# A decoder block on one core: the group loop written out, and the end of cross-attention and the work around the gate in a new order

## The diff under test

The hardware loops become Python loops, so every body stands in the program with constant addresses and wait values. Of the four steps of cross-attention, the last one's sums, reciprocals and products and the third one's turns and values move to the top of the next body; two of the 16 products by the reciprocals (k = 12 and 13) go from GpSimd to VectorE; `add_x(g, 0)` moves ahead of `inverses(g, 2)`; the statistics of the third norm are taken tile by tile as the tiles are finished. Around the gate, TensorE's `up(e, 2)` goes ahead of the turning of the combine weights, and VectorE's first half of unit 1 goes into the gate's chain.

```diff
+    BY_DVE = (XQ * UX - 4, XQ * UX - 3)
+    BY_POOL = [k for k in range(XQ * UX) if k not in BY_DVE]
...
         def run(eng, both):
             both(None, 0)
-            with eng.Fori(0, GROUPS - 1) as e:
+            for e in range(GROUPS - 1):
                 both(e, e + 1)
             both(GROUPS - 1, None)
...
# TensorE, top of the body
                 if e is not None:
+                    turn(e, UX - 2, (0, 1))
+                    project(e, UX - 3)
+                    turn(e, UX - 2, (2, 3))
+                if g is not None:
+                    pe.wait_ge(ctxT_ready, 2 * g + 2)
+                    values_of(g, 0)
+                if e is not None:
+                    values(e, UX - 2)
                     turn(e, UX - 1)
                     project(e, UX - 2)
                 if g is not None:
-                    pe.wait_ge(ctxT_ready, 2 * g + 2)
-                    values_of(g, 0)
+                    values_of(g, 1)
                 if e is not None:
                     values(e, UX - 1)
                 if g is not None:
-                    values_of(g, 1)
+                    values_of(g, 2)
...
# TensorE, around the gate
-                    for n in (5, 6, 7):
+                    moments(g, 5)
+                unit(e, 0)
+                if g is not None:
+                    for n in (6, 7):
                         moments(g, n)
-                unit(e, 0)
-                if g is not None:
                     scores_1(g, 0)
                     scores_1(g, 1)
+                if e is not None:
+                    up(e, 1)
+                if g is not None:
                     scores_2(g, 0)
                     keys_of(g, 1)
                 if e is not None:
-                    up(e, 1)
                     down_to(e, 0)
+                    up(e, 2)
                     wait_free(pe, e, "combS")
...
                     weight(e, 1)
-                for k in (2, 3):
-                    unit(e, k)
+                    down_to(e, 1)
+                    weight(e, 2)
+                unit(e, 3)
...
# TensorE, cross-attention
-                    for u in range(UX + 1):
+                    for u in range(UX):
+                        if u >= 2:
+                            turn(g, u - 2)
                         if u + 1 < UX:
                             scores(g, u + 1)
+                        if u >= 3:
+                            project(g, u - 3)
                         if u >= 2:
                             values(g, u - 2)
-                        if 1 <= u < UX:
-                            turn(g, u - 1)
-                        if u >= 3:
-                            project(g, u - 3)
...
# ScalarE, cross-attention (its drain and the gate follow TensorE's order)
-                    for u in range(UX + 1):
+                    for u in range(UX):
                         for q in range(XQ):
-                            if u < UX:
-                                exp_x(g, XQ * u + q)
+                            if u >= 2:
+                                PT_moved(g, XQ * (u - 2) + q)
                             if q == 0 and u >= 3:
                                 O_moved(g, u - 3)
-                            if u >= 2:
-                                PT_moved(g, XQ * (u - 2) + q)
-                    O_moved(g, UX - 2)
+                            exp_x(g, XQ * u + q)
...
# VectorE, in the gate's chain, after the first of two top picks
+                        hidden_3(e, 1)
...
# VectorE, new
+            def normalise_x(g):
+
+                for n, k in enumerate(BY_DVE):
+                    dve.wait_ge(rx_ready, 2 * UX * g + k // 2 + 1)
+                    V.tensor_tensor(pr[k % PR], pr[k % PR],
+                                    rx[:, k // XQ % 2, k % XQ].unsqueeze(2).to_broadcast([P, HALF, S]),
+                                    ALU.mult).then_inc(pd_ready, 1)
+
+            def stats_e(e, u):
+
+                dve.wait_ge(xattn_added, UX * e + u + 1)
+                for t in (2 * u, 2 * u + 1):
+                    V.bn_stats(stats["e"][:, t, :], xe[:, t, :])
...
             def both(e, g):
                 links["a"] = links["e"] = 0
                 if e is not None:
+                    inverses(e, UX - 1, "e")
+                    normalise_x(e)
                     add_x(e, UX - 3)
+                    for u in range(UX - 2):
+                        stats_e(e, u)
...
                 if e is not None:
                     add_x(e, UX - 2)
+                    stats_e(e, UX - 2)
...
-                    norm(e, "e", xe, var3_ready)
+                    norm(e, "e", xe, var3_ready, T - 2)
...
                 if g is not None:
-                    for u in range(UX + 1):
-                        if u < UX:
-                            maxima(g, u)
+                    for u in range(UX):
+                        maxima(g, u)
                         if u == 0:
                             result(e, 1)
-                        if u:
+                        else:
+                            if u == UX - 1:
+                                add_x(g, 0)
                             inverses(g, u - 1)
-                        if u == UX - 1:
-                            add_x(g, 0)
```

More of the change, by code:

```diff
@@ L50, in decoder_block @@
     o_v = out.rearrange("(g b) s d -> g (b s) d", b=GB).rearrange("g (t p) d -> g p t d", p=P)
-    att = ["ctxT_0", "ctxT_1", "V_0", "V_1", "xnT1_0", "xnT1_1", "V_2", "V_3", "KT_0"]
+    att = ["ctxT_0", "ctxT_1", "V_0", "V_1", "V_2", "xnT1_0", "xnT1_1", "V_3", "KT_0"]
     att += [f"M_{n}" for n in range(8)]
@@ L221, in decoder_block @@
         Qx_ready, mx_ready, dx_ready, pr_ready = sem("Qx_ready"), sem("mx_ready"), sem("dx_ready"), sem("pr_ready")
-        rx_ready, pn_ready, pT_ready = sem("rx_ready"), sem("pn_ready"), sem("pT_ready")
+        rx_ready, pn_ready, pd_ready, pT_ready = sem("rx_ready"), sem("pn_ready"), sem("pd_ready"), sem("pT_ready")
         On_ready, xattn_added = sem("On_ready"), sem("xattn_added")
@@ L229, in decoder_block @@
         vec_a, vec_e = sem("vec_a"), sem("vec_e")
-        LINKS_A, LINKS_E = 40, 28
+        LINKS_A, LINKS_E = 38, 30
         read = {"gate": (dg_ready, 1, 0), "combS": (combT_ready, 3, 0), "combT_0": (combT_ready, 3, 1),
@@ L328, in _ @@
                 sp.dma_start(w_sb[:, E:E + 2, :], ws.rearrange("d (e i) -> d e i", i=EI)).then_inc(loaded_e, 16)
-            with sp.Fori(1, GROUPS) as g:
+            for g in range(1, GROUPS):
                 sp.wait_ge(xr_ready, g)
-                sp.dma_start(xin[:], x_v[bass.ds(g, 1)].rearrange("a p t d -> (a p) t d")).then_inc(x_loaded, 16)
+                sp.dma_start(xin[:], x_v[g]).then_inc(x_loaded, 16)
                 sp.wait_ge(ctxT_ready, 2 * g)
-                sp.dma_start(cin[:], c_v[bass.ds(g, 1)].rearrange("a p t d -> (a p) t d")).then_inc(c_loaded, 16)
+                sp.dma_start(cin[:], c_v[g]).then_inc(c_loaded, 16)
         @block.gpsimd
@@ L386, in store @@
                 pool.wait_ge(out_ready, CHUNKS * e + c + 1)
-                dst = o_v[e] if isinstance(e, int) else o_v[bass.ds(e, 1)].rearrange("a p t d -> (a p) t d")
-                pool.dma_start(dst[:, QT * c:QT * c + QT, :], xo[:, QT * c:QT * c + QT, :]).then_inc(stored, 16)
+                pool.dma_start(o_v[e][:, QT * c:QT * c + QT, :], xo[:, QT * c:QT * c + QT, :]).then_inc(stored, 16)
             def both(e, g):
@@ L420, in both @@
                         u, q = k // XQ, k % XQ
+                        if k in BY_DVE:
+                            continue
                         pool.wait_ge(rx_ready, 2 * UX * g + k // 2 + 1)
@@ L607, in scores, with turn @@
                                 last.then_inc(fulled(name), 1)
-            def turn(g, u):
-                for q in range(XQ):
+            def turn(g, u, quads=range(XQ)):
+                for q in quads:
                     k = XQ * u + q
@@ L614, in turn @@
                     wait_free(pe, g, name)
-                    pe.wait_ge(pn_ready, XQ * UX * g + k + 1)
+                    if k in BY_DVE:
+                        pe.wait_ge(pd_ready, 2 * g + BY_DVE.index(k) + 1)
+                    else:
+                        pe.wait_ge(pn_ready, len(BY_POOL) * g + BY_POOL.index(k) + 1)
                     src = pr[k % PR].rearrange("p h s -> p (h s)")
@@ L677, in both @@
                 if e is not None:
-                    turn(e, UX - 1)
-                    project(e, UX - 2)
+                    turn(e, UX - 2, (0, 1))
+                    project(e, UX - 3)
+                    turn(e, UX - 2, (2, 3))
                 if g is not None:
@@ L683, in both @@
                 if e is not None:
+                    values(e, UX - 2)
+                    turn(e, UX - 1)
+                    project(e, UX - 2)
+                if g is not None:
+                    values_of(g, 1)
+                if e is not None:
                     values(e, UX - 1)
                 if g is not None:
```

(59 more changed lines are left out.)

## The program it belongs to

```python
x = x + agent_attention(layernorm(x), Wqkv, Wo, bo)   # 16 heads of 64, 8 pooled agents per head
# cross-attention: 16 heads of 8
Q, K, V = split(layernorm(x) @ Wq.T), split(ctx @ Wk.T), split(ctx @ Wv.T)
attn = softmax(Q @ K^T / sqrt(8) + causal)
x = x + concat(attn @ V) @ Wo.T
# feed-forward
xf = layernorm(x)
scores = softmax(xf @ gate_w.T)                        # 16 experts in 4 groups of 4
...                                                    # + gate_b; best 2 groups by their top 2, best 2 experts
combine = sum(one_hot(idx) * weights)                  # weights: the scores without gate_b
h = silu(xf @ We1 + be1) * (xf @ We3 + be3)            # per expert, 64 wide
y = sum_e combine_e * (h_e @ We2_e + be2_e)
z = silu(xf @ ws1 + bs1) * (xf @ ws3 + bs3) @ ws2 + bs2
x = x + y + z
```

## Baseline

| | |
|---|---|
| median of 3 runs (lowest to highest) | 1203.6 us (1200.0 to 1203.84) |
| profiled execution: its time, its span | 1206.25 us, 1204.3 us |
| mean granted TensorE clock | 0.918 |
| busy: TensorE matmuls, weight loads | 980.4 us (81%), 777.9 us (65%) |
| busy: VectorE, ScalarE, GpSimd | 778.2 us (65%), 578.7 us (48%), 237.2 us (20%) |
| chain that ended last: PE, DVE, issue, POOL, ACT | 48%, 17%, 17%, 9%, 6% |
| a 128x512 product on VectorE (`hT`, line 1135) | 687 ns |
| the same on GpSimd (`PXUT`, line 423) | 1040 ns |

### One profiled run, no edit

How to read it: one execution, slowest core, us unless ns; L and a number is a source line. 1 busy time by engine, 2 the same in 40 slices (tenths; PEclk the granted TensorE clock), 3 DMA queues, 4 the chain that set the end, 5 groups by cost and what they waited for, 6 DMA issues and landing times.

```text
span 1204.3 us, 24165 instructions
## 1 busy us (share of the span) xinstructions
PE 980.4 (81%) x9023; PEld 777.9 (65%) x9069; DVE 778.2 (65%) x1825; ACT 578.7 (48%) x1148; POOL 237.2 (20%) x236
## 2 busy tenths in 40 slices
PE   6656889968898688977899688977899778996677
PEld 5543678747785477845787376855778457874466
DVE  3356766675657767676666857677676766668454
ACT  4434645365444564355553664445643564536222
POOL 6001410043000520014100440005200241004200
PEclk9887889988899898989899898998989898998789
DMA  5300010000100010000100001000100000000000
GB/s 141 76 1 1 2 36 1 10 10 3 36 9 10 2 37 1 10 10 3 36 1 10 10 3 36 10 10 3 37 1 10 10 4 1 1 10 9 1 1 18
DMA packets 28925, 18.64 MB, mean 15 GB/s; under 512 B 7649, under 2 KB 27394, under 8 KB 28802
## 3 DMA queue, kind: packets, MB, share of 16 engines
q1 hardware_dynamic: 26914, 12.48, 3.9%
q0 software_dynamic: 1280, 4.20, 1.1%
q10 hardware_dynamic: 608, 0.27, 0.1%
HBM read 12.62 MB, written 4.19 MB: 14 GB/s over the span
## 4 chain that ended last, share of the span: by engine, by line
PE 48%; DVE 17%; issue 17%; POOL 9%; ACT 6%; SPq 1%; DMA 0%; DVEq 0%; POOLq 0%; ACTq 0%
PE banks L507 8%; PE banks L488 6%; PE banks L668 5%; POOL PXUT L423 5%; PE banks L490 4%; PE banks L489 4%; PE banks L750 2%; POOL KQ L423 2%; DVE stats_a L1036 2%; DVE mx L1183 2%; PE banks L578 2%; DVE lx L1195 2%; PE banks L497 1%; PE banks L708 1%; PE banks L538 1%
## 5 line engine op out<-in xcount | busy, mean ns | idle before, releaser
L855 ACT ACTIVATE sil<-banks,b 128x512 f32<-128x512 f32 x144 | 99.6, 692 | 209.6 <-PE banks L490 207.5
L1131 DVE SCALAR_TENSOR_TENSOR sil<-banks,b,sil 128x512 f32<-128x512 f32 x128 | 95.9, 749 | 102.1 <-ACT sil L855 90.0
L507 PEld LDWEIGHTS banks<-w,hT 128*128 128x128 f32 x1152 | 156.6, 198 | 7.8 <-issue 2.7
L507 PE MATMUL banks<-w,hT 128*128 128x128 f32 x1152 | 156.9, 280 | 3.1 <-DVE hT L1135 0.5
L848 ACT COPY M<-banks 128x512 f32<-128x512 f32 x208 | 125.0, 613 | 32.3 <-PE banks L668 15.5
L388 POOL DMA_DIRECT2D out_x<-xn x16 | 12.9, 809 | 565.6 <-DVE xn L1141 565.6
L423 POOL TENSOR_TENSOR PXUT<-PXUT,rx 128x512 f32<-128x512 f32 x96 | 97.0, 1040 | 126.9 <-DVE rx L1197 126.9
L1135 DVE TENSOR_TENSOR hT<-sil,banks 128x512 f32<-128x512 f32 x128 | 87.9, 687 | 19.1 <-DVE sil L1131 3.3
L618 PE MATMUL banks<-ident,PXUT 128*128 128x128 f32 x384 | 66.2, 311 | 36.7 <-ACT M L848 32.0
L488 PE MATMUL banks<-xnT3l,w1h 128*128 128x512 f32 x144 | 78.0, 542 | 12.7 <-ACT combsT L848 10.3
L618 PEld LDWEIGHTS banks<-ident,PXUT 128*128 128x128 f32 x384 | 46.1, 155 | 58.5 <-POOL PXUT L423 35.4
(11 more groups left out here) (197 smaller groups left out, 2102.4 us busy)
## 6 DMA issues: line engine op xcount, KB each, us to landing
xin<-in_x SPq DMA_DIRECT2D x8, 512.0 KB, 3.9
cin<-in_ctx SPq DMA_DIRECT2D x8, 512.0 KB, 5.0
out_x<-xn POOLq DMA_DIRECT2D x16, 256.0 KB, 2.8
KQ<-in_L_attn_Wqkv SPq DMA_DIRECT2D x3, 512.0 KB, 5.1
KQ<-in_L_ffn_We SPq DMA_DIRECT2D x2, 512.0 KB, 4.6
KQ<-in_L_attn_Wo SPq DMA_DIRECT2D x1, 512.0 KB, 7.7
w<-in_L_ffn_We SPq DMA_DIRECT2D x1, 512.0 KB
woM<-xwT SPq DMA_DIRECT2D x16, 8.0 KB, 1.8
```

What stands on the lines that cost most here:

```text
L507: mm(ps(name)[:, P * t:P * t + P], hT[:, k % 2, P * t:P * t + P], w2[:, pair[k], :], start=(n == 0 and t == 0), stop=False, skip_group_che ...
L855: nc.scalar.activation(sil[:, k % 2, :], ps(f"H1_{k}")[:], ACT.Silu, bias=b1[:, pair[k]:pair[k] + 1]).then_inc(sil_ready, 1)
L1131: V.scalar_tensor_tensor(sil[:, k % 2, :], ps(f"H3_{k}")[:], b3[:, p:p + 1], sil[:, k % 2, :], ALU.add, ALU.mult).then_inc(hid_ready, 1)
```

## A guess before measuring

VectorE was taken to pace cross-attention, TensorE to limit the shortened seam. Seams 39 and 7 us plus gate 16 us make 62, less 8 for TensorE: 54 us off 1203.6, so 1150 us, range 1128 to 1178.

## Timing with the edit

New time over old: 0.968, so faster.

The changed kernel takes 1164.74 us in the median of four runs (1164.65 to 1165.22), the kernel before 1203.72 us beside it. The ratio is 0.968, with an interval of 0.9655 to 0.9705: 39 us less.

The account below looks back on a forecast made before the run.

Parts of the forecast that it names:

- Seam, 6.5 us forecast at each of six back edges: Between two groups: VectorE's 5.00 us wait at add_x(0) and 2.94 us back edge go, less two multiplications; 39 us in all.
- Back edges as a sum of their own: At the loop's back edge: VectorE's 2.94 us idle, put down to issue, goes when the loop is written out.
- Gate, 2 us a body forecast, 16 us in all: Around the combine weights' turning: unit 2's 2.6 us of matmuls fill TensorE's gap, VectorE's new 0.75 us delays; eight bodies.
- Cross-attention itself, "next to nothing": In the cross-attention steps VectorE, busy 7.83 of 8 us, sets the pace; the new order there gains next to nothing.
- TensorE as the limit of the shortened seam, 8 us taken off: In the shortened seam TensorE is nearly full and its order makes waits: 1.2 us off for each of seven seams.
- The two products moved to VectorE, 0.69 us each: At the seam: two multiplications taken from GpSimd add 0.69 us each to VectorE.
- The way to a slower kernel, waits for instructions all along: Written-out program: three 2.9 us instruction stalls in each of nine bodies cost 78 us, time about 1220 us; slower 0.03.

## Review

### Why the prediction came out within its range, and 15 us too low

**Outcome.** Forecast were 1150 us (1128 to 1178); measured are 1164.7 us against 1203.7, a gain of 39 us in place of 54. The direction and the place were right; three terms of the sum were mis-sized, and the sum held two of them to be independent that are not. Errors of both signs met in the total, so that it lies in the range is in part luck. Over the six bodies between the second and the eighth pooled sum, the seams were to give 32 us after all deductions and the gate 12, 44 us; the trace has 41 at the seams and 8 between the gate and cross-attention, less 13 for the new wait ahead of the third step's reciprocals and 4 for a longer cross-attention, 32 us.

**Main cause.** The kernel is faster because the seam between two groups is 6.9 us shorter per body (21.3 to 14.4 us from the third step's reciprocals to the pooled sum, mean of six bodies), and that takes both the new order of the seam and the written-out loops. With the loops alone written out the kernel took 1199.9 us, 4 us less than before (ratio 0.9977, 0.9955 to 0.9999); with the new order alone, in the loops, 1189.8 us, 14 us less; with both 1164.7 us, 39 us less. In the old order the back edge's 2.9 us lay partly beside other waits. In the new order TensorE is busy 12.9 of 14 us and VectorE 12.6, so little is left to hide a gap: put back into it, the loops cost 25 us. The seam was then 3.9 us longer in each body: 3.0 us of VectorE's gap, and the rest behind TensorE's gap of 3.0 to 3.4 us, in which the clock fell at all six back edges.

**Seam, 6.5 us forecast at each of six back edges.** Right as a size: a typical seam went from 20.95 to 14.37 us, 6.6 us. Wrong was the step that the 5.00 us of VectorE's idle time ahead of the old add_x(0) would go by moving that operation in earlier. There it waits as well, 1.0 to 2.3 us each time, for the projection, which waits for ScalarE's copies of the turned probabilities. The stretch ahead of the third step's reciprocals grew from 2.9 to 5.0 us. With add_x(0) moved behind those inverses the kernel took 1155.1 us, 9.6 us less, against 15 us missed. Of the 1.5 us a body that this gave, 0.9 us stand at the seam; 0.6 us came at the gate and behind it, with 3.4 us less of the lower clock in each body. The forecast should have followed TensorE's chain to that projection, as it did for the old place.

**Back edges as a sum of their own.** 2.94 us times six, 17.6 us, were added to the rest. Alone they gave 4 us: the old seam shortened by 2.1 us per body, and then, in the stage of the gate, the clock fell to its lower level while TensorE was busy with the moments, so that 24 matmuls took 4.38 us in place of 2.92 us. Time taken out of one stretch came back in part in another, through the clock, and the forecast had no term for it. The Trainium skill, "Runtime: NRT & Kernel Launch", § Instruction fetch mechanics, says that a taken branch whose target is not in the fetched pages forces a fetch before execution can go on. The traces agree, as far as they show it: VectorE has gaps of 2.8 to 3.0 us ahead of an add_x, six of them, put down to issue, and none when the loops are written out. No run shows the fetch itself.

**Gate, 2 us a body forecast, 16 us in all.** With the gate's old order in the changed kernel it took 1173.6 us, so the new order is worth 9 us. Unit 2's matmuls do fill the old gap of 2.68 us, but behind the turning TensorE has no work left that waits for nothing, and waits 2.81 us for unit 1's product. The lower clock did not go either: of the typical body 6.8 us lay at it behind the combine weights before, and now 3.4 us do, in unit 3, and another 3.4 us ahead of them, while TensorE is busy. In bodies without that second fall the stretch from the gate to the combine weights took 12.0 us with the new order and 12.9 us with the old one; with it, 13.0 and 14.4 to 14.6 us.

**Cross-attention itself, "next to nothing".** Nearly right: 26.0 us became 26.7 us. The changed kernel with the gate's old order has 25.8 us with the same code, so the new order of cross-attention is not what costs; in the changed kernel the granted clock was 0.50 and 0.68 over 12 us in that stage, and 0.87 and 0.78 in the other.

**TensorE as the limit of the shortened seam, 8 us taken off (for seven seams, where the sum has eight).** Not needed in that form: with TensorE busy 12.9 of 14 us the seam reached its forecast length. TensorE's order showed in the waits of add_x(0) instead.

**The two products moved to VectorE, 0.69 us each.** They took 0.63 and 1.53 us, 2.07 us together. The row they were priced by was of a product that reads one operand from PSUM; they read both from SBUF while GpSimd works on its own products. A product of the same size with both operands in SBUF took 0.69 us while GpSimd stood still. It made no difference clear of noise: with all products on GpSimd the kernel took 1164.4 us. The Trainium skill, "GPSIMD Engine Reference", § 2 Architecture, says that GpSimd's SBUF ports are shared with VectorE. The trace agrees: two products took 2.81 us on GpSimd beside VectorE's, four took 4.05 us when VectorE had none.

**The way to a slower kernel, waits for instructions all along.** Did not happen: "issue" fell from 17% to 3% of the chain. With the loops alone written out it is at 2%, for a gain of 4 us, so the share says nothing of the gain.

**Open.** Why the clock falls ahead of the combine weights while TensorE is busy was not settled. It does so in five of six bodies of the changed kernel, of the written-out kernel, and of the changed one with the gate's old order; in one of six of the kernel before; and in none of the written-out kernel with add_x(0) behind the last inverses. Nor was it settled how much of each kernel's gain would be left if the clock fell alike in all.

### What to carry to other kernels

Price a removed wait by what stands behind it: move the operation on paper and follow its producer's chain to the new place. Here one such step was worth 9.6 us, and moving one line of the written-out kernel gave 20.6 us, more than half of what the whole reordering of all engines added to it (35 us). In both a part was the clock's: 0.6 of 1.5 us a body in the first, 1.2 of 3.0 in the second. Reorder a seam and write its loop out together, and measure them together: alone they gave 14 and 4 us, together 39 us. Where a kernel's TensorE changes clock in each body, expect 1 to 2 us a body of gain or loss that no wait explains: here bodies of one kernel, with the same work, took 133.8 to 136.1 us. A share of "issue" in the chain is no price: it fell from 17% to 2% for 4 us.

### What the runs showed of the hardware that was not expected

- TensorE's granted clock fell to 1.2 GHz in the midst of work: in windows with 2.00 of 2 us busy it went from 1.00 to 0.57 and 0.58 and then back to 1.00 (the kernel before with its loops written out). TensorE's longest idle gap in the 15 us ahead of the fall was 1.09 us; ahead of a like fall in the changed kernel, to 0.55 and 0.59, it was 0.40 us.
- The back edge of a loop of about 2,700 profiled instructions over all engines cost VectorE 2.8 to 3.0 us of idle time and TensorE 17.3 us in six times; written out, neither had such a gap there. In the new order with the loops, TensorE's gap was 3.0 to 3.4 us, and its granted clock fell in it six times of six; with 2.6 to 3.1 us in the old order, once of six.
- VectorE's product of two 128x512 float32 operands from SBUF took 0.63 us for the first and 1.53 us for the second beside GpSimd's, and 0.69 us with GpSimd idle. GpSimd's took 1.36 and 1.49 us beside them and 1.04 us alone.
